# Moving one shared unit behind the routed slots, and the first roundings from GpSimd to VectorE

## The edit

Four shared units run ahead of the slots and four behind them. The subtractions that make h_lo for the shared units ahead of the slots move from POOL to DVE, between steps of the routing; POOL keeps the row moves and the roundings of the slots. The ranking's triangles and counts are bf16, made by POOL in a part of the buffer `odd`. The inversion stands before `g1(3)`, and the places and sources are worked out ahead of the slot table. At the end, additions, mixes and moments are put in another order for four units.

```diff
-FIRST = 5
+FIRST = 4
...
-        mine = rt("mine", (P, 2, TILES, E))
+        mine = odd[:, 26 * P:28 * P].rearrange("p (k t e) -> p k t e", k=2, e=E)
...
-        both = rt("both")
+        both = rt("both", dt=BF16)
+        order_b = odd[:, 28 * P:29 * P].bitcast(BF16)
+        BEFORE, ONES = order_b[:, 0:P], order_b[:, P:2 * P]
...
         def _(pool):
-            def lo(u):
-                par = u % 2
-                for q in range(2):
-                    pool.wait_ge(s_hhi[q], rounded(u))
-                    pool.tensor_tensor(h1_lo[:, par, 4 * q:4 * q + 4, :], h1[:, 4 * q:4 * q + 4, :],
-                                       h1_hi[:, par, 4 * q:4 * q + 4, :].bitcast(F32), ALU.subtract).then_inc(s_hlo[q], 1)
...
-            for u in range(FIRST - 1):
-                lo(u)
+            pool.tensor_copy(order_b, small[:, EARLY:EARLY + 2 * P]).then_inc(s_order, 1)
             pool.wait_ge(keep["s_rows_d"], 16 * PAIRS)
             pool.wait_ge(s_source, 1)
             gather(FIRST)
             gather(FIRST + 1)
-            lo(FIRST - 1)
...
+            pe.wait_ge(s_order, 1)
             pe.wait_ge(s_picked, 1)
...
-            pe.matmul(RB[:, 256:256 + E], ONES, n_exp[:], start=True, stop=True).then_inc(s_rank, 1)
+            pe.matmul(RB[:, 256:256 + E], small[:, EARLY + P:EARLY + 2 * P], n_exp[:], start=True, stop=True).then_inc(s_rank, 1)
             for u in range(1, FIRST):
-                g1(u)
                 if u == 3:
...
                     mm.then_inc(s_inverse, 1)
+                g1(u)
                 g2(u - 1)
...
             w2l(0)
-            xl(2)
+            h1l(0, 0)
...
             step(dve.scalar_tensor_tensor(odd_by[:], full_end, -2.0, odd_by[:], ALU.mult, ALU.add))
+            h1l(0, 1)
+            xl(2)
...
             n = K_TOP * TILES
+            h1l(1, 0)
+            h1l(1, 1)
             for part in range(2):
...
+            h1l(2, 0)
+            h1l(2, 1)
+            dve.wait_ge(keep["s_rows_d"], 16 * PAIRS)
+            give(0)
+
+            dve.wait_ge(s_inverse, 1)
...
+            dve.tensor_tensor(sources[:], source_f[:], wrap_f[:], ALU.add).then_inc(s_source, 1)
             step(dve.tensor_tensor(cmp[:, 0:FULL, :], full_end.unsqueeze(1).broadcast_to([P, FULL, E]),
...
             dve.tensor_copy(slot_e[:], slot_f[:]).then_inc(s_pos, 1)
 
-
+            give(1)
+            h1l(3, 0)
+            h1l(3, 1)
...
-            dve.wait_ge(keep["s_rows_d"], 16 * PAIRS)
-            give(0)
-            xl(4)
-
-            dve.wait_ge(s_inverse, 1)
...
-            give(1)
+            w1l(1)
+            xl(FIRST)
             step(dve.tensor_tensor(b2_rows[:, 0:E, :], b2_rows[:, 0:E, :],
                                    b2_rows[:, E:E + 1, :].broadcast_to([P, E, M]), ALU.add))
-            give(2)
-            w1l(1)
-            xl(FIRST)
...
             h1l(LAST + 1, 1)
+            xl(LAST + 3)
             mix(0)
             mix(1)
             give(LAST)
             mix(2)
+            h1l(LAST + 2, 0)
             mix(3)
-            h1l(UNITS - 1, 0)
+            h1l(LAST + 2, 1)
             moments(0, 1, 2, 3)
-            h1l(UNITS - 1, 1)
+            give(LAST + 1)
             moments(4, 5, 6, 7)
             mix(6)
+            h1l(UNITS - 1, 0)
             mix(7)
             scale(0)
+            h1l(UNITS - 1, 1)
             mix(4)
-            dve.wait_ge(s_y, LAST + 1)
+            dve.wait_ge(s_y, LAST + 2)
             mix(5)
             moments(8, 9, 10, 11)
-            give(LAST + 1)
-            dve.wait_ge(s_y, LAST + 2)
+            give(LAST + 2)
+            dve.wait_ge(s_y, LAST + 3)
             moments(12, 13)
```

More of the change, by code:

```diff
@@ L679, in experts @@
     br2, b1_in, b2_rows = (keep[k] for k in ("br2", "b1_in", "b2_rows"))
-    RAMP, BEFORE, ONES = small[:, 4 * P:5 * P], small[:, EARLY:EARLY + P], small[:, EARLY + P:EARLY + 2 * P]
-    IDENT = small[:, 3 * P:4 * P]
+    RAMP, IDENT = small[:, 4 * P:5 * P], small[:, 3 * P:4 * P]
     END = EARLY + 2 * P + E * E
@@ L774, in experts @@
         s_ro = sem("s_ro")
-        s_picked = sem("s_picked")
+        s_order, s_picked = sem("s_order"), sem("s_picked")
         s_rank = sem("s_rank")
@@ L1271, in _ @@
             step(dve.tensor_tensor(rank[:], rank[:], key[:], ALU.add))
-            step(dve.tensor_tensor(mine[:], pick[:], rank[:].unsqueeze(1).broadcast_to([P, 2, TILES, E]), ALU.mult))
-            step(dve.tensor_reduce(pos_f[:], mine[:], X, ALU.add))
+            step(dve.tensor_tensor(mine, pick[:], rank[:].unsqueeze(1).broadcast_to([P, 2, TILES, E]), ALU.mult))
+            step(dve.tensor_reduce(pos_f[:], mine, X, ALU.add))
             step(dve.tensor_copy(pos[:], pos_f[:]))
@@ L1293, in _ @@
                                   RAMP.unsqueeze(1).broadcast_to([P, n // 2, P]), ALU.is_equal).then_inc(s_in_row, 1)
+            h1l(2, 0)
[3 more added lines that the diff above has]
+            dve.wait_ge(s_inverse, 1)
+            held_row, held_tile = (RB[:, INVERSE + i * SLOT_TILES:INVERSE + (i + 1) * SLOT_TILES] for i in range(2))
+            issue(dve.tensor_scalar(place_f[:], held_tile, 1.0, float(DUMP - P), ALU.is_ge, ALU.mult))
+            step(dve.tensor_scalar(wrap_f[:], held_tile, float(P), None, ALU.mult))
+            step(dve.tensor_tensor(wrap_f[:], wrap_f[:], held_row, ALU.add))
+            issue(dve.tensor_tensor(place_f[:], place_f[:], wrap_f[:], ALU.add))
+            step(dve.tensor_scalar(source_f[:], wrap_f[:], -float(P), 0.0, ALU.add, ALU.max))
+            issue(dve.tensor_scalar(wrap_f[:], source_f[:], float(TOKENS), -float(TOKENS), ALU.is_ge, ALU.mult))
+            step(dve.tensor_tensor(places[:], place_f[:], EMPTY, ALU.max))
+            dve.tensor_tensor(sources[:], source_f[:], wrap_f[:], ALU.add).then_inc(s_source, 1)
             step(dve.tensor_tensor(cmp[:, 0:FULL, :], full_end.unsqueeze(1).broadcast_to([P, FULL, E]),
```

## What the kernel has to compute

```python
h = _L0_tok_ref(x, scharr)                       # edge filter, 8 images of 256 x 256
h = _layernorm(h + _L0_attn_ref(h, ...))         # long convolution by FFT
h = _layernorm(h + _L0_ffn_ref(h, ...))

def _L0_ffn_ref(x, Wr1, br1, Wr2, br2, Ws1, bs1, Ws2, bs2, We1, be1, We2, be2):
    # E = 8 experts, K = 2 of them for each of 2048 tokens, C = 256, I = 1024
    logits = jax.nn.relu(xf @ Wr1 + br1) @ Wr2 + br2
    gates = jax.nn.softmax(logits, axis=-1)
    tg, ti = jax.lax.top_k(gates, K)
    tg = jax.nn.softmax(tg / K, axis=-1)
    out = jax.nn.silu(xf @ Ws1 + bs1) @ Ws2 + bs2
    for e in range(E):
        h = jax.nn.silu(xf @ We1[e] + be1[e]) @ We2[e] + be2[e]
        w = jnp.sum(tg * (ti == e), axis=-1)
        out = out + w[:, None] * h
    return out
```

## The kernel as it stood

| what | value |
|---|---|
| time, median of 3 runs | 499.88 us (499.35 to 501.81) |
| the profiled execution's own time, and its span | 501.36 us, 499.6 us |
| busy: PE, DVE, ACT, POOL | 446.4, 365.6, 313.7, 260.4 us |
| chain that ended last: PE, DVE, issue | 59%, 6%, 5% of the span |
| PE busy in 185 to 200 us, and its granted clock | 15.00 us, 1.00 |
| PE busy in 175 to 185 us, and its granted clock | 6.43 us, 0.83 |
| PE busy in 480 to 490 us (its last matmuls) | 3.68 us |
| DVE busy in 470 to 480, 480 to 490 us | 9.82, 9.65 us |

### Profiler output for the unedited kernel

How to read it: one execution, slowest core, us unless ns; L and a number is a source line. 1 busy time by engine, 2 the same in 40 slices (tenths; PEclk the granted TensorE clock), 3 DMA queues, 4 the chain that set the end, 5 groups by cost and what they waited for, 6 DMA issues and landing times.

```text
span 499.6 us, 9059 instructions
## 1 busy us (share of the span) xinstructions
PE 446.4 (89%) x3430; PEld 405.4 (81%) x3430; DVE 365.6 (73%) x475; ACT 313.7 (63%) x574; POOL 260.4 (52%) x171
## 2 busy tenths in 40 slices
PE   0789979988699979999999999999999999999970
PEld 0676646434599979999999999999999999999970
DVE  5815897541689963678976878887886998685895
ACT  6574224333775507868886886878676787688532
POOL 3012778860064555428866785869676787351000
PEclk9999999987699989999999999999999999999995
DMA  8415711111000064666877685777587677501904
GB/s 283 131 22 143 274 55 42 37 49 42 1 1 1 1 247 142 239 217 220 284 223 293 205 280 191 247 295 258 195 265 276 212 251 264 190 33 46 313 1 168
DMA packets 28033, 82.89 MB, mean 166 GB/s; under 512 B 3461, under 2 KB 18382, under 8 KB 21206
## 3 DMA queue, kind: packets, MB, share of 16 engines
q1 hardware_dynamic: 23008, 70.08, 42.0%
q0 software_dynamic: 3744, 10.23, 5.3%
q10 hardware_dynamic: 1238, 2.01, 1.1%
HBM read 72.59 MB, written 9.31 MB: 164 GB/s over the span
## 4 chain that ended last, share of the span: by engine, by line
PE 59%; DVE 6%; issue 5%; DMA 1%; ACT 1%; POOL 0%; SPq 0%; DVEq 0%; POOLq 0%
PE psum L1067 27%; PE psum L1052 24%; PE psum L1045 4%; PE psum L1047 2%; DVE hrow L1359 2%; PE psum L1081 2%; DVE stats L1343 1%; DMA raw<-ys_d 1%; DVE h_lo L1165 1%; DMA ys_d<-y,places 1%; PE psum L1092 1%; ACT hrow L1015 0%; POOL ys_d L886 0%; DVE scratch L1159 0%; DVE mv L1347 0%
## 5 line engine op out<-in xcount | busy, mean ns | idle before, releaser
L1067 PE MATMUL psum<-w_hi,h_hi 128*128 128x256 f32 x440 | 127.3, 289 | 4.5 <-issue 4.5
L1052 PE MATMUL psum<-x_split,w_hi 128*128 128x256 f32 x736 | 120.6, 287 | 5.4 <-DVE w_lo L1216 3.0
L1067 PE MATMUL psum<-w_lo,h_hi 128*128 128x256 f32 x440 | 125.0, 284 | 0.0
L1067 PE MATMUL psum<-w_hi,h_lo 128*128 128x256 f32 x440 | 125.0, 284 | 0.0
L1052 PEld LDWEIGHTS psum<-x_split,w_hi 128*128 128x128 f32 x736 | 103.0, 195 | 6.7 <-issue 3.4
L1067 PEld LDWEIGHTS psum<-w_hi,h_hi 128*128 128x128 f32 x440 | 85.0, 193 | 4.6 <-issue 4.6
L1067 PEld LDWEIGHTS psum<-w_lo,h_hi 128*128 128x128 f32 x440 | 85.1, 194 | 0.0
L1067 PEld LDWEIGHTS psum<-w_hi,h_lo 128*128 128x128 f32 x440 | 85.0, 193 | 0.0
L886 POOL DMA_INDIRECT ys_d<-y,places x39 | 70.8, 1816 | 16.0 <-issue 8.1
L1052 PE MATMUL psum<-x_split,w_lo 128*128 128x256 f32 x368 | 74.9, 285 | 0.0
L1165 DVE TENSOR_TENSOR h_lo<-scratch,h_hi 128x1024 fp32r<-128x1024 f32 (+1 forms) x54 | 56.3, 1042 | 24.2 <-POOL h_hi L873 20.9
(11 more groups left out here) (198 smaller groups left out, 802.0 us busy)
## 6 DMA issues: line engine op xcount, KB each, us to landing
raw<-in_W_dram SPq DMA_DIRECT2D x26, 1024.0 KB, 5.1
odd<-in_W_dram SPq DMA_DIRECT2D x26, 1024.0 KB, 5.1
image<-in_x_dram SPq DMA_DIRECT2D x8, 768.0 KB, 5.8
rows_d<-hrow SPq DMA_DIRECT2D x4, 512.0 KB, 2.9
raw<-ys_d SPq DMA_DIRECT2D x8, 256.0 KB, 4.9
odd<-ys_d SPq DMA_DIRECT2D x8, 256.0 KB, 6.5
b_rows<-in_b_dram ACTq DMA_DIRECT2D x1, 1152.0 KB
out_dram<-hrow SPq DMA_DIRECT2D x1, 1024.0 KB, 4.4
```

Of the source, the lines that this page charges most:

```text
L1052: mm = pe.matmul(to, w[:, wpar, c, i], x_split[:, par, part, c, :], start=(n == 0 and c == 0), stop=(n == 2 and c == 1))
L1067: mm = pe.matmul(RB[:, 0:M] if last and j else G2[par][:, j * M:(j + 1) * M], h[:, par, ic, j * P:(j + 1) * P], w[:, wpar, ic, :], start=( ...
```

## A guess before measuring

PE was taken to bound both stretches the change touches, except where it waits; -2.8 - 6.0 + 3.0 - 6.7 = -12.5 us gave about 487.5 us, range 483.5 to 494.

## Measured

Faster: a run takes 2.5% less time than it did.

The changed kernel takes 488.36 us, median of 4 runs (487.35 to 488.83), against 499.94 us before. The ratio is 0.9753, 95% interval 0.9733 to 0.9772: 2.5% faster. The profiled execution took 488.83 us, its span is 487.0 us, and PE is busy for 441.9 us of it (446.4 before).

The account below looks back on a forecast made before the run.

Parts of the forecast that it names:

- The bf16 ranking: Ahead of the slots on PE: one bf16 pass replaces two in float32, taking about 2.8 us off the ranking's 3.25.
- a price: At the first slot, reached one unit (11.5 us) earlier, before its weights are ready: 3 us charged with the clock.
- a tail's gain: At the end: rows come 11.5 us earlier against PE's end for 4 us more DVE work; tail shrinks some 6.7 us.
- The wait behind the inversion: PE's 4.52 us stand, then 48 matmuls at 7.28 us, not 5.76; DVE's chain stretched beside POOL's h_lo: 6.0 us go.
- The way to the other side: Stretched operations not POOL's doing: inversion 11 us late, weights 5 more, half the tail's gain lost, 503 us; slower 0.06.

## Review

### Why the prediction was right

The forecast was 487.5 us, in a range of 483.5 to 494; 488.36 was measured. The main cause of the gain is that DVE's routing chain is no longer held up by POOL's subtractions: with only these moved to DVE in the kernel before, PE's time fell by 6.0 us, and the kernel took 493.60 us, 6.5 less than the kernel before. The bf16 ranking is worth 2.8 us. The tail (the time behind PE's last matmul) fell by 6.0 us. With five units ahead and three behind, and all else ahead of the slots as in the changed kernel, the kernel took 489.67 us, so by the medians nine tenths of the gain are there without the move of a unit. The move itself takes 5.1 us off the tail and adds 2.2 us to PE's time: 2.9 us by one trace of each kernel, 1.3 us by the medians, which the scatter of the runs does not tell from nothing. The sum came as near as it did partly by luck: a price 0.8 us too high and a tail's gain 0.7 us too large cancel.

- *The wait behind the inversion (the 32 matmuls of one-hot tiles), with its loss of clock, was put at 6.0 us and laid to POOL, whose subtractions for h_lo, the low part of a split product, stretched DVE's chain.* Shown both ways: with only the making of h_lo moved to DVE in the kernel before, PE's time fell by 6.0 us; with h_lo put back on POOL in the changed kernel it took 495.84 us, 7.5 more. The one-hot tiles were forecast for 163.5 us and were ready at 162.2. The way to the other side that the prediction named, that the stretched operations were not POOL's doing, fell with these two runs. Not all of the stretch made the wait: in the kernel before with four units ahead and four behind, POOL's first six subtractions stretch DVE as they did, only the last two ahead of the wait come later, and it fell from 4.52 to 0.45 us.
- *The bf16 ranking was put at 2.8 us.* It went from 3.71 us (with the counts, still float32) to 0.80, and with float32 put back alone the kernel took 491.18 us, 2.8 more.
- *3 us were charged for the first slot coming one unit sooner.* The step was sized a little high. PE's time was 2.2 us more than with five units ahead and three behind and all else ahead of the slots as changed. The slot table was ready at 169.8 us (forecast 171) and the first weights landed at 176.2 (177 to 179), PE waited 0.9 us ahead of each of the first two slots, and the granted clock stayed at 1.00, so no clock was lost. That the inversion stands ahead of unit three is what holds this down: put back behind that unit's first product alone, PE waited 5.61 us for the first slot, and the kernel took 494.86 us. What the new order of places and slot table adds was not run alone.
- *The tail was to shrink by 6.7 us, since the rows come one unit earlier against PE's end.* It shrank by 6.04: the second scale came at PE's end, not 0.7 us ahead of it. In the changed kernel as before, some 9.9 us pass from the second scale to the end, so the tail follows that scale. DVE began to mix 11.1 us earlier against PE's end (11.5 in the prediction) and took 31.3 us from there to the second scale, 5.1 more than before (4 in the prediction). The prediction's own 11.5 less 4 makes 7.5 and not 6.7, and it does not say where the 0.8 went. What it left out is that DVE does not work through: it stood 4.2 us of these, 2.0 before, the longest time 1.56 us ahead of the first scale for ACT's square root, which stands behind that unit's work on ACT and a table load of 1.28 us. That the unit's place makes the tail is seen from both sides: with five and three in the changed kernel it was 14.98 us, with four and four in the kernel before 9.95. But the order of the steps at the end changed along with the place.

What the sum did not say is that the parts need each other. In the kernel before, four units ahead and four behind alone took 501.36 us: the tail fell by 6.0 us and the wait behind the inversion by 4.1, but PE then waited 6.6 us for the first slot's rows and 1.0 us for an h_lo, and lost clock.

### What to carry to other kernels

Where short operations on VectorE take some 2 us each, and 0.2 us elsewhere, see whether GpSimd computes beside them before the chain on VectorE is called long: here doing GpSimd's subtractions on VectorE shortened that chain. Look also for the one stretch that the next engine waits for; the others may cost nothing. Work that needs nothing from the routed part can fill either end of a kernel: here one unit moved behind shortened the tail by 5.1 us and cost 2.2 us on PE with a short routing chain, and with the long one the move gained nothing.

### What the runs showed of the hardware that was not expected

The blocking works the other way too, by the traces; no run changes this alone. In the changed kernel two of POOL's roundings, one behind the other, take 1.19 us with no subtraction of DVE beside them, and 3.31 us with one of 2.28 us from 184.01 us on:

```profile
184.00 3.31 POOL L867 CAST h_hi<-scratch 128x512 fp32r<-128x512 f32 x2 [5.28 <-ACT scratch L932]
...
246.95 1.19 POOL L867 CAST h_hi<-scratch 128x512 fp32r<-128x512 f32 x2
```

Three more such pairs (194.22, 216.19 and 235.57 us) took 2.12, 2.50 and 2.50 us; all four end 1.02 to 1.03 us behind the end of the subtraction beside them. The 0.91 us ahead of the second slot seem to hang on this: by the chain of waits an h_lo and a w_lo of DVE follow those roundings, by its timeline then an x_split, and then PE's matmul.

The loss of clock differed with the wait before it. None was seen behind waits of 0.9 us (granted clock 1.00). Behind 4.5 us in the kernel before, 48 matmuls took 7.28 us, and behind 5.6 us, with the inversion back behind unit three's first product, 7.72, both in place of 5.76. With h_lo back on POOL, behind 4.8 us, the second half of the inversion took 1.20 us, as long as the whole in the kernel before, and the next 48 matmuls 6.76. With four and four units alone, behind 6.6 us and then 1.0, the next 24 took 5.46 us in place of 2.88. In each of these the granted clock stood near 0.50, the lower of its two levels (1.2 of 2.4 GHz), and then at 1.00 again.
